# Filling a gather's destination with each table's last row ahead of the gathers

## What was changed

One row of each table, the last, is loaded and spread to all 128 partitions (end_row). The tile x is filled with it ahead of the gathers: blocks 0 and 1 by ScalarE copies, blocks 2 to 7 by six transfers within the chip's memory, of two blocks of one table each, on SyncE's queue. The gathers get a bound of rows - 2, so that ids at the last row transfer nothing. Each gather waits for the fill of its place.

```diff
-        x = sb("x", [P, UNITS, S, HALF])
+        x = sb("x", [P, 2, BLOCKS, S, HALF])
+        end_row = sb("end_row", [P, 2, HALF])
...
         @block.sync
             sp.dma_start(w1[:, :, :], dW1.rearrange("(c p) n -> p c n", p=P)).then_inc(w1_landed, 16)
+            for i, b in enumerate(range(FIRST, BLOCKS, CHUNK)):       # FIRST, CHUNK = 2, 2
+                for table in range(2):
+                    if i == 0:
+                        sp.wait_ge(end_row_landed[table], 16)
+                    sp.dma_start(x[:, table, b:b + CHUNK, :, :].rearrange("p b s c -> p (b s) c"),
+                                 end_row[:, table:table + 1, :].to_broadcast([P, CHUNK * S, HALF])).then_inc(chunk_filled[i][table], 16)
             row = lambda v: v.rearrange("(r n) -> r n", n=P)
             sp.wait_ge(vec_zeroed, 1)
             sp.dma_start(vec_rows[R_B1:R_B2, :], row(db1)).then_inc(vec_landed, 16)
...
         @block.gpsimd
+                b, table = k // 2, k % 2
+                if b < FIRST:
+                    pool.wait_ge(filled, k + 1)
+                elif (b - FIRST) % CHUNK == 0:
+                    pool.wait_ge(chunk_filled[(b - FIRST) // CHUNK][table], 16)
                 for s in range(S):
-                    t = (k // 2) * S + s
+                    t = b * S + s
                     pool.indirect_dma_start(
-                        out=x[:, k, s, :], out_offset=None, in_=TABLES[k % 2],
-                        in_offset=bass.IndirectOffsetOnAxis(ap=row_ids[:, k % 2, t:t + 1], axis=0),
+                        out=x[:, table, b, s, :], out_offset=None, in_=TABLES[table],
+                        in_offset=bass.IndirectOffsetOnAxis(ap=row_ids[:, table, t:t + 1], axis=0),
+                        bounds_check=TABLES[table].shape[0] - 2, oob_is_err=False,
                     ).then_inc(x_landed[k], 16)
...
         @block.scalar
+            for table in range(2):
+                rows = TABLES[table].shape[0]
+                act.dma_start(end_row[:, table, :], TABLES[table][rows - 1:rows, :].to_broadcast([P, HALF])).then_inc(end_row_landed[table], 16)
             act.preload_act_table(ACT.Relu)
+            def fill(k):
+                if k < 2:
+                    act.wait_ge(end_row_landed[k], 16)
+                nc.scalar.activation(x[:, k % 2, k // 2, :, :], end_row[:, k % 2:k % 2 + 1, :].to_broadcast([P, S, HALF]), ACT.Copy).then_inc(filled, 1)
+            for k in range(2 * FIRST):
+                fill(k)
             act.wait_ge(w1_landed, 16)
```

More of the change, by code:

```diff
@@ L118, in recommender @@
         ids_landed = [sem("user_ids_landed"), sem("item_ids_landed")]
+        end_row_landed = [sem("user_end_row_landed"), sem("item_end_row_landed")]
+        filled = sem("filled")
+        FIRST, CHUNK = 2, 2
+        chunk_filled = [[sem(f"chunk_filled{b}_{table}") for table in range(2)] for b in range(FIRST, BLOCKS, CHUNK)]
         vec_landed, w1_landed = sem("vec_landed"), sem("w1_landed")
@@ L369, in transpose_unit @@
                         last = nc.tensor.transpose(tp[k % 2][:, c * N + s * P:c * N + (s + 1) * P],
-                                                   x[:, k, s, c * P:(c + 1) * P], ident[:, :])
+                                                   x[:, k % 2, k // 2, s, c * P:(c + 1) * P], ident[:, :])
                 last.then_inc(xT_done, 1)
```

## The program it belongs to

```python
ue = user_emb[user]          # 2048 x 256
ie = item_emb[item]          # 2048 x 256
x0 = jnp.concatenate([ue, ie], axis=-1)
x1 = x0 * (x0 @ cw1)[:, None] + x0
x2 = x0 * (x1 @ cw2)[:, None] + x1
h = jax.nn.relu(x0 @ dW1 + db1)      # 512 -> 256
h = jax.nn.relu(h @ dW2 + db2)       # 256 -> 128
h = jax.nn.relu(h @ dW3 + db3)       # 128 -> 64
out = jnp.concatenate([x2, h], axis=-1) @ Wo + bo
```

## Baseline

| what | value |
| --- | --- |
| measured time, median of three runs | 69.61 us (69.51 to 70.44) |
| span of the profiled execution | 98.3 us |
| TensorE busy | 66.3 us (68%) |
| ScalarE, VectorE, GpSimd busy | 29.2, 34.7, 32.1 us |
| gathers' queue, share of the 16 DMA engines' span | 40.9% for 4.20 MB |
| hardware queue (all other loads) | 2.8% for 0.72 MB |
| user ids, issue to landing | 1.6 us |

### Profiler output for the unedited kernel

One profiled execution on the slowest core, in us unless ns is written; L12 is line 12 of the kernel. 1 busy time (PEld: TensorE's weight loads), 2 busy tenths in 40 slices (PEclk: granted clock), 3 DMA queues, 4 the chain that ended last, 5 costly groups with the idle time before them and its releaser, 6 DMA issues.

```text
span 98.3 us, 1403 instructions
## 1 busy us (share of the span) xinstructions
PE 66.3 (68%) x541; PEld 55.8 (57%) x541; DVE 34.7 (35%) x87; ACT 29.2 (30%) x59; POOL 32.1 (33%) x38
## 2 busy tenths in 40 slices
PE   3990896406800400002699999999999999999961
PEld 3990795306600300002459878978879788887741
DVE  4324032002002100003047439368375493664751
ACT  5040324004000000000082176273561844627140
POOL 2578777777777777770000000000000000000000
PEclk9999579965597555555555999999999999999999
DMA  0676889799998989898880000000000000000000
GB/s 6 191 144 90 102 83 107 82 90 95 92 83 87 95 93 98 83 98 92 97 88 7 0 0 0 7 0 0 0 10 0 0 0 0 3 7 0 0 0 3
DMA packets 3098, 5.00 MB, mean 51 GB/s; under 512 B 1285, under 2 KB 2068, under 8 KB 3092
## 3 DMA queue, kind: packets, MB, share of 16 engines
q0 software_dynamic: 1536, 4.20, 40.9%
q1 hardware_dynamic: 1556, 0.72, 2.8%
HBM read 4.91 MB, written 0.01 MB: 50 GB/s over the span
## 4 chain that ended last, share of the span: by engine, by line
PE 56%; issue 27%; DMA 7%; POOL 6%; ACT 1%; DVE 1%
PE h1p L385 11%; PE tp L369 8%; PE h1p L386 8%; PE h1p L390 8%; POOL x L174 6%; DMA x<-L_rec_user_emb,row_ids 6%; PE dot_bank L420 5%; PE h_bank L431 3%; PE h_bank L402 3%; PE dot_bank L440 3%; PE h_bank L405 2%; PE h_bank L403 2%; DMA ids<-r_user 2%; PE dot_bank L445 1%; PE h_bank L489 1%
## 5 line engine op out<-in xcount | busy, mean ns | idle before, releaser
L187 ACT ACTIVATE xT_hi<-tp 128x512 fp32r<-128x512 f32 x16 | 9.6, 598 | 47.7 <-remote 30.1
L385 PE MATMUL h1p<-xT_hi,w_hi 128*128 128x256 f32 x64 | 20.1, 333 | 4.6 <-issue 4.6
L386 PE MATMUL h1p<-xT_hi,w_lo 128*128 128x256 f32 x64 | 18.2, 303 | 0.0
L402 PE MATMUL h_bank<-h_hi,w_hi 128*128 128x256 f32 x16 | 5.7, 358 | 18.4 <-issue 18.4
L385 PEld LDWEIGHTS h1p<-xT_hi,w_hi 128*128 128x128 f32 x64 | 13.4, 209 | 7.7 <-issue 7.7
L174 POOL DMA_INDIRECT x<-L_rec_item_emb,row_ids x16 | 16.1, 1004 | 4.9 <-issue 4.9
L174 POOL DMA_INDIRECT x<-L_rec_user_emb,row_ids x16 | 15.3, 956 | 6.3 <-issue 4.6
L266 DVE TENSOR_TENSOR xT_lo<-tp,xT_hi 128x512 fp32r<-128x512 f32 x16 | 11.1, 692 | 17.7 <-issue 8.9
L293 DVE TENSOR_SCALAR h_hi<-h1p,neg_b 128x256 fp32r<-128x256 f32 x16 | 7.6, 477 | 22.2 <-remote 20.9
L402 PEld LDWEIGHTS h_bank<-h_hi,w_hi 128*128 128x128 f32 x16 | 3.2, 201 | 19.4 <-issue 19.4
L369 PE MATMUL tp<-ident,x 128*128 128x128 f32 x64 | 11.4, 307 | 3.7 <-DMA x<-L_rec_user_emb,row_ids 3.7
(11 more groups left out here) (54 smaller groups left out, 50.3 us busy)
## 6 DMA issues: line engine op xcount, KB each, us to landing
w<-L_rec_dW SPq DMA_DIRECT2D x1, 512.0 KB
x<-L_rec_user_emb,row_ids POOLq DMA_INDIRECT x16
x<-L_rec_item_emb,row_ids POOLq DMA_INDIRECT x16, 9.4
w<-L_rec_dW SPq DMA_DIRECT2D x1, 128.0 KB
vec_rows<-L_rec_db SPq DMA_DIRECT2D x2, 0.5 KB
vec_rows<-L_rec_cw SPq DMA_DIRECT2D x2, 2.0 KB
w<-L_rec_dW SPq DMA_DIRECT2D x1, 32.0 KB
ids<-r_user SPq DMA_DIRECT2D x1, 8.0 KB, 1.6
```

Of the source, the lines that this page charges most:

```text
L187: nc.scalar.activation(xT_hi[:, k, :, :], tp[k % 2][:, :], ACT.Copy).then_inc(hi_ready, 1)
L385: mm(out, w1_hi[:, wc, cols], xT_hi[:, k, c, :], start=(wc == 0), stop=False)
L386: mm(out, w1_lo[:, wc, cols], xT_hi[:, k, c, :], start=False, stop=False)
L402: mm(h2p, w2_hi[:, c, :], h1_hi[:, b % 2, c, :], start=(c == 0), stop=False)
```

## Forecast, written ahead of the run

TensorE was taken to bound the kernel once it has data. From 69.6 us, a start 9.2 us later less 1.5 us for skipped rows gave 77.3 us; the forecast was 77.0 us, range 71 to 82.

## On the chip

Change in run time: +11.0%.

The changed kernel takes 77.63 us (77.16 to 77.91, four runs) against 69.79 us (69.51 to 70.44) for the kernel before in the same comparison: a ratio of 1.110, with a 95% interval from 1.103 to 1.117. It is 7.8 us slower. The profiled execution took 77.16 us and has a span of 75.3 us, so here the span is 1.9 us under the time.

The account below looks back on a forecast made before the run.

Parts of the forecast that it names:

- The time is the start plus a fixed amount of TensorE's work: Whole kernel: TensorE bounds it once it has data; blocks 2 to 7 take 37.8 us without a gap.
- The start moves by 9.2 us, to 19.5: At the start: the first unit is transposed at about 19.5 us instead of 10.30, adding 9.2 us.
- The delay is the order within one queue: SyncE's queue: serving transfers in order, it lands vec_rows behind the six fills, at 19 to 21 us.
- The skipped rows give back 1.5 us: Gathers: fewer gathered rows save about 1.5 us, from stalls and the waits for units 1 and 2.
- a span of 68.3 us: Kernel before: the span reckoned without the profile's long pauses, 10.3 + 8.0 + 6.3 + 37.8 + 5.9 us.
- 1.3 us were left for stalls: Kernel before: the measured 69.61 us leaves about 1.3 us for stalls, so fewer gathered bytes give back little.
- ScalarE's four fills cost nothing: At the start: ScalarE's four fills of about 0.6 us end before dW1 lands and cost nothing.
- The way to the other side: Small loads pass the fills, vec_rows lands near 9 us, gathers land sooner: about 67.5 us; faster by over 2%, chance 0.17.

## Review

### Why the prediction was right, and where its terms were off

The main cause was the one forecast: TensorE's first work on the data needs vec_rows, the tile of biases and vectors, and vec_rows comes in behind 3.1 MB of fills. TensorE waits 11.63 us for it and transposes the first unit at 18.53 us, against 9.41 us in a second profile of the kernel before (span 69.0 us, without the long pauses of the first). Putting the fills behind the small loads brought the time from 77.63 to 72.88 us; nothing else was moved. The forecast of 77.0 us (71 to 82) met 77.63 us.

- **The time is the start plus a fixed amount of TensorE's work.** Held. Blocks 2 to 7 take 37.8 us before and after. The span behind the first transpose is 56.8 us in the changed kernel, 57.0 us in the kernel before with ids that spread the reads, and 57.1 us in a version whose first unit is gathered without a fill. It is 59.6 us in the kernel before, whose TensorE still waits 3.2 us for later gathers.
- **The start moves by 9.2 us, to 19.5.** Right in sum (9.1 us between the two profiles), by errors that cancel, so the closeness is luck. The fills were reckoned at the 191 GB/s of the best slice of the kernel before; while they ran, the DMA engines moved 333 to 347 GB/s, at which 3.1 MB take about 9 us and not 14 to 16.5. Against that, the last rows landed at about 4.7 and 6.1 us and not at 3.5, so that the first fill was issued at 4.79 us and the second at 6.06. And the issues behind or among the fills became slow: the six fills took SyncE 6.08 us, that wait included, and the seven small loads 16.87 - 10.90 = 5.97 us, where those seven took 2.81 us (2.12 to 4.93) before.
- **The delay is the order within one queue.** Only half right. With the small loads on ScalarE's queue, issued from 7.38 us on, vec_rows was still not transposed before 17.86 us and the time was 76.63 us. Being in another queue is no way past the fills; the likely reason is that the DMA engines, which both queues share, are full (busy share 1.03 and 1.05 from 5 to 15 us). Fills in pieces of 4 KB instead of 1 KB left the time at 77.65 us although they began 1.4 us later, so the bytes count for most of it and the number of pieces for little.
- **The skipped rows give back 1.5 us.** The mis-sized term: they give back 3.8 us, measured by gathering every row in the changed kernel (81.44 us). They also do it in another place than reckoned. TensorE waits for no gather in that version; the gathers delay the last small load, which lands 5.11 us after its issue instead of 1.75, and vec_rows is transposed at 21.84 us instead of 18.26. The 1.5 us came from a wrong base as well. It took the first profile's 10.30 us and its block 0 for TensorE's own pace, though TensorE's granted clock was 0.52 there from 10 to 13 us and 1.00 in the second profile; and it set a span of 68.3 us against a time of 69.61 us, where later profiles have spans 1.8 to 1.9 us under their times. So 1.3 us were left for stalls. In the second profile TensorE waits 5.5 us for gathers, since seven rows in eight are the same row: with ids that spread the reads, the kernel before takes 66.60 us, 3.2 us less, and 0.9 us of these waits are left. In the trace this shows as gathers that take 8.0 us to land, against 2.8 us with spread rows.
- **ScalarE's four fills cost nothing.** True only because the longer wait hides them. The first gather began at 6.41 us instead of 3.31, behind a row that is read 128 times and a fill. With the fills behind the small loads this was the next wait: TensorE stood until 12.05 us for unit 0 and the kernel took 72.88 us, still 3.1 us over the kernel before.
- **The way to the other side**, small loads that pass the fills, did not happen. The gain that it hoped for was there: with unit 0 gathered as before, the row read once and the rest filled by ScalarE and VectorE, the kernel takes 68.03 us, 0.974 of the kernel before (0.969 to 0.979).

The clock has no term of its own in the sum. TensorE had stood idle for 11.6 us, and its granted clock was 0.50 (1.2 GHz) from 15 to 20 us and 0.78 from 20 to 25; products of 256 columns took 0.41 us there and 0.28 us later. From the first unit's transpose to the first product behind the second's it is 22.36 - 18.53 = 3.8 us, against 10.71 - 7.85 = 2.9 us with spread rows at a granted clock of 1.00, so an estimate of the cost is 1.0 us. The forecast held most of it without saying so, since its block 0 came from a profile with the low clock.

So the sum between the two profiled spans, 69.0 and 75.3 us, is a start 9.1 us later and 59.6 - 56.8 = 2.8 us less behind it: 6.3 us. The measured medians are 7.8 us apart. The other 1.5 us are in no span: the second profile of the kernel before is of an execution of 70.87 us, 1.1 us over its median, and the profile after is of the shortest of four, 0.5 us under its own.

### What to carry to other kernels

Before bulk transfers are put ahead of small ones, ask which small load gates the first work, and issue that one first: 3.1 MB of fills turned loads of a few KB into a wait of 11.6 us, and a second queue did not get around it. Nor are bulk transfers free behind them: with vec_rows in time, the same fills cost about 3.8 us more as DMAs than as copies by ScalarE and VectorE (73.32 against 69.55 us). A saving in bytes is worth what waits for those bytes: here the skip was worth 3.8 us, while the fills that made it possible cost 11.7 us (from 69.78 us to the 81.44 us of the changed kernel with every row gathered). When a profiled execution is far from the measured time, profile once more before taking a pace from it.

### What the runs showed of the hardware that was not expected

- Gathering one row again and again is slow: 4,096 rows of 1 KB kept the DMA engines busy for 42.9 us where seven in eight were one of two rows, and for 14.4 us where they were spread over 8,192 rows of each table. Reading one row 128 times for end_row took 4.0 and 4.9 us to land, and the user ids issued beside it landed in 2.8 us instead of 1.6.
- While the on-chip fills ran in pieces of 1 KB, the DMA engines moved 333 to 347 GB/s over all queues; in pieces of 4 KB four slices of 1.9 us had 367 to 389 GB/s.
- The issue of a DMA took up to 1.4 us while the DMA engines were full, against 0.22 to 0.67 us before.
